# A Mamba-style mixer and an FFN on one core: SiLU of the channels by tanh with a last step on VectorE, SiLU of the gates one tile at a time straight from PSUM

### Which function is being tuned?

```python
proj = hidden_states @ W_in.T
u, gate = jnp.split(proj, 2, axis=-1)
x = jnp.transpose(u, (0, 2, 1))
x = conv_general_dilated(x, conv_w[:, None, :], (1,), padding=[(K - 1, 0)], feature_group_count=D, ...)
u = jax.nn.silu(jnp.transpose(x, (0, 2, 1)) + conv_b)
ssm_p = u @ Wx.T
dt, Bm, Cm = jnp.split(ssm_p, [R, R + N], axis=-1)
dt, Bm, Cm = _rmsnorm(dt, dt_ln_w), _rmsnorm(Bm, b_ln_w), _rmsnorm(Cm, c_ln_w)
delta = jax.nn.softplus(dt @ Wdt.T + dt_bias)

def step(state, xs):
    d_t, B_t, C_t, u_t = xs
    state = jnp.exp(d_t[..., None] * A) * state + (d_t * u_t)[..., None] * B_t[:, None, :]
    return (state, jnp.einsum('bdn,bn->bd', state, C_t))
...
y = jnp.swapaxes(ys, 0, 1) + u * D_param
y = y * jax.nn.silu(gate)
return y @ W_out.T
```

### What does the change do?

For u tiles, the Silu instruction is replaced by x/2 * (1 + tanh(x/2)). The convolution weights and biases are halved once on VectorE after they are loaded (taps). u_tap writes to a scratch tile and u_conv works there; ScalarE writes the Tanh of it back into the product's PSUM bank, and a new VectorE instruction makes (tanh + 1) * scratch into the channel tile. The bank and the scratch tile are held until then, and tiles go one by one, where four went together. The wait for the old readers of the channel tile (o_mm of the sequence two before) moves from u_tap to this last step. For gate tiles the copy is left out: ScalarE's Silu reads the bank and writes the scratch tile, one tile at a time. The durations given to the scheduler change with it, and so the order of the instructions of all engines is worked out anew. What is left out of the diff only renames waits for u_silu and g_silu.

```diff
@@ -43,7 +43,6 @@
 UNITS = [(b, g, n) for b in range(NSEQ) for g in range(NG) for n in range(N)]
 PER_SEQ = NG * N
 BANKS, SCRATCH, RAW, SPLIT = 3, 4, 4, 4
-U_SILU = 4
 DECAYS, TURNED, DRIVES = 3, 2, 3
 GATES_BEFORE = (4, 12, 12, 4)
 
@@ -61,11 +60,6 @@
     if UNITS[s][2] == 0:
         return [(("first", (s, tt)), ("first", (s, tt)))]
     return [(("add", (s, tt)), ("add", (s, tt))), (("scale", (s, tt)), ("sum", (s, tt)))]
-
-
-def u_done(b, j):
-
-    return "u_silu", (b, j | (U_SILU - 1))
 
 
 def norm_stage(name, s, tt):
@@ -261,29 +255,24 @@
 
     def u_job(b, j, due):
         key = (b, j)
-        split_product("u_mm", key, j, due, [], [])
-        put("ACT", due + 3, 0.69, "u_tap", key, [("u_mm", (b, j, HT - 1)), ("consts", 0)] + (
-            [("o_mm", (b - 2, h, DT - 1)) for h in range(HT)] if b > 1 else []))
-        put("DVE", due + 3.5, 2.18, "u_conv", key, [("u_tap", key)], give=[("bank", ("u_mm", key))])
-        if j % U_SILU == U_SILU - 1:
-
-            put("ACT", due + 4, 0.6 * U_SILU + (2.55 if b else 0.0), "u_silu", key, [("u_conv", (b, i)) for i in range(j - U_SILU + 1, j + 1)])
+        split_product("u_mm", key, j, due, [], [("scratch", ("u", key))])
+        put("ACT", due + 3, 0.69, "u_tap", key, [("u_mm", (b, j, HT - 1)), ("taps", 0)])
+        put("DVE", due + 3.5, 2.18, "u_conv", key, [("u_tap", key)])
+        put("ACT", due + 4, 0.53, "u_tanh", key, [("u_conv", key)])
+        put("DVE", due + 4.5, 0.585, "u_silu", key, [("u_tanh", key)] + ([("o_mm", (b - 2, h, DT - 1)) for h in range(HT)] if b > 1 else []),
+            give=[("bank", ("u_mm", key)), ("scratch", ("u", key))])
         return 8 * 0.69
 
     def g_job(b, j, due):
         key = (b, j)
         late = [("delta_mm", (0, 0, GT - 1))] if b == 0 and j < GATES_BEFORE[0] else []
         split_product("g_mm", key, DT + j, due, late, [("scratch", ("g", key))])
-        put("ACT", due + 3, 0.5, "g_copy", key, [("g_mm", (b, j, HT - 1))], give=[("bank", ("g_mm", key))])
-        if j % 2:
-
-            put("ACT", due + 4, 3.75, "g_silu", key, [("g_copy", (b, i)) for i in (j - 1, j)])
-            for i in (j - 1, j):
-                put("SP", due + 4, 0.35, "g_store", (b, i), [("g_silu", key)], give=[("scratch", ("g", (b, i)))], kb=256)
+        put("ACT", due + 3, 3.2, "g_silu", key, [("g_mm", (b, j, HT - 1))], give=[("bank", ("g_mm", key))])
+        put("SP", due + 4, 0.35, "g_store", key, [("g_silu", key)], give=[("scratch", ("g", key))], kb=256)
         return 8 * 0.69
 
     def ssm_job(b, due):
-        whole = [u_done(b, j) for j in range(DT)]
+        whole = [("u_silu", (b, j)) for j in range(DT)]
         if b == 0:
 
             for i in range(DT // WK):
@@ -461,6 +450,7 @@
     for i in range(2, 2 * NG):
         split_ahead((DT_TILE + i // 2, i % 2), -150 + 12 * i)
     put("SP", -188, 1.5, "consts", 0)
+    put("DVE", -180, 0.5, "taps", 0, [("consts", 0)])
     put("ACT", -30, 1.1, "lora_high", 0, [("consts", 0), ("u_mm", (0, DT // 2, 0))])
     put("DVE", -20, 1.1, "lora_rest", 0, [("lora_high", 0)])
     put("SP", -20, 0.35, "rows_load", 0, [("u_mm", (0, DT - 1, 0))], kb=2048)
...
@@ -933,7 +923,11 @@
             engine.memset(dt_rest[R:P, :].bitcast(F32), 0.0).then_inc(halves_zeroed)
             engine.memset(lora_rest[0:R, :].bitcast(F32), 0.0).then_inc(halves_zeroed)
             for _, stage, key in plan.work["DVE"]:
-                if stage == "scan":
+                if stage == "taps":
+                    e.wait_ge(const_loaded, CONSTS)
+                    engine.tensor_scalar(conv_b[:, :], conv_b[:, :], 0.5, None, ALU.mult)
+                    engine.tensor_scalar(conv_w[:, :, :], conv_w[:, :, :], 0.5, None, ALU.mult).then_inc(signal["taps"])
+                elif stage == "scan":
                     s, t = key
                     state = drive[s % DRIVES][:, t, :]
                     e.wait_ge(*done("drive", s))
@@ -950,7 +944,7 @@
                                                 ALU.mult, ALU.add).then_inc(signal["add"])
                 elif stage == "u_conv":
                     b, j = key
-                    bank, conv = banks[place["bank", ("u_mm", key)]], chan[b % 2][:, j, :]
+                    bank, conv = banks[place["bank", ("u_mm", key)]], scratch[place["scratch", ("u", key)]]
                     e.wait_ge(*done("u_tap", key))
                     for back in range(1, KC):
                         m = engine.scalar_tensor_tensor(conv[:, back:T], bank[:, 0:T - back], conv_w[:, j, KC - 1 - back:KC - back],
@@ -960,6 +954,14 @@
                             linked += 1
                             e.wait_ge(vector_chain, linked)
                     m.then_inc(signal["u_conv"])
+                elif stage == "u_silu":
+                    b, j = key
+                    conv, bank = scratch[place["scratch", ("u", key)]], banks[place["bank", ("u_mm", key)]]
+                    e.wait_ge(*done("u_tanh", key))
+                    if b > 1:
+                        for h in range(HT):
+                            e.wait_ge(*done("o_mm", (b - 2, h, DT - 1)))
+                    engine.scalar_tensor_tensor(chan[b % 2][:, j, :], bank[:, :], 1.0, conv[:, :], ALU.add, ALU.mult).then_inc(signal["u_silu"])
                 elif stage == "dt_low":
                     e.wait_ge(*done("dt_cols", key))
                     if key:
@@ -1187,33 +1189,19 @@
                     engine.activation(pair[:, 0, 0:cols], raw[place["raw", key]][:, 0:cols], ACT.Copy).then_inc(signal["w_high"])
                 elif stage == "u_tap":
                     b, j = key
+                    conv = scratch_of(("u", key))
                     e.wait_ge(*done("u_mm", (b, j, HT - 1)))
-                    e.wait_ge(const_loaded, CONSTS)
-                    if b > 1:
-                        for h in range(HT):
-                            e.wait_ge(*done("o_mm", (b - 2, h, DT - 1)))
-                    engine.activation(chan[b % 2][:, j, :], banks[place["bank", ("u_mm", key)]][:, :], ACT.Identity, bias=conv_b[:, j:j + 1],
+                    e.wait_ge(*done("taps", 0))
+                    engine.activation(conv[:, :], banks[place["bank", ("u_mm", key)]][:, :], ACT.Identity, bias=conv_b[:, j:j + 1],
                                       scale=conv_w[:, j, KC - 1:KC]).then_inc(signal["u_tap"])
-                elif stage == "u_silu":
-                    b, j = key
-                    tiles = range(j - U_SILU + 1, j + 1)
-                    for i in tiles:
-                        e.wait_ge(*done("u_conv", (b, i)))
-                    for i in tiles:
-                        m = engine.activation(chan[b % 2][:, i, :], chan[b % 2][:, i, :], ACT.Silu)
-                    m.then_inc(signal["u_silu"])
-                elif stage == "g_copy":
-                    gate = scratch_of(("g", key))
-                    e.wait_ge(*done("g_mm", (*key, HT - 1)))
-                    engine.activation(gate[:, :], banks[place["bank", ("g_mm", key)]][:, :], ACT.Copy).then_inc(signal["g_copy"])
+                elif stage == "u_tanh":
+                    e.wait_ge(*done("u_conv", key))
+                    engine.activation(banks[place["bank", ("u_mm", key)]][:, :], scratch[place["scratch", ("u", key)]][:, :], ACT.Tanh).then_inc(signal["u_tanh"])
                 elif stage == "g_silu":
                     b, j = key
-                    e.wait_ge(*done("g_copy", (b, j - 1)))
-                    e.wait_ge(*done("g_copy", (b, j)))
-                    for i in (j - 1, j):
-                        gate = scratch[place["scratch", ("g", (b, i))]]
-                        m = engine.activation(gate[:, :], gate[:, :], ACT.Silu)
-                    m.then_inc(signal["g_silu"])
+                    gate = scratch_of(("g", key))
+                    e.wait_ge(*done("g_mm", (b, j, HT - 1)))
+                    engine.activation(gate[:, :], banks[place["bank", ("g_mm", key)]][:, :], ACT.Silu).then_inc(signal["g_silu"])
                 elif stage == "ssm_square":
                     if before["scratch", ("twice", key)] is not None:
                         e.wait_ge(*done(*before["scratch", ("twice", key)]))
...
```

More of the change, by code:

```diff
@@ L482, in make_plan @@
                 put("POOL", q - 8.5, 2.48, "du", (b, g, half), [("softplus", (b, g, half))] + ([("du", (b, g, 0))] if half else []) +
-                    [u_done(b, g * GT + t) for t in (2 * half, 2 * half + 1)] + ([("drive", s - 1)] if s else []))
+                    [("u_silu", (b, g * GT + t)) for t in (2 * half, 2 * half + 1)] + ([("drive", s - 1)] if s else []))
             for half in range(2 if g else 0):
@@ L756, in _ @@
                     i = place["scratch", ("g", key)]
-                    e.wait_ge(*done("g_silu", (key[0], key[1] | 1)))
+                    e.wait_ge(*done("g_silu", key))
                     engine.dma_start(gates_dram[key], scratch[i][:, :]).then_inc(gate_stored[i], 16)
@@ L881, in _ @@
                         for k in range(tt * WK, (tt + 1) * WK):
```

(4 more changed lines are left out.)

### What did one profiled run look like?

One profiled execution on the slowest core, in us unless ns is written; L12 is line 12 of the kernel. 1 busy time (PEld: TensorE's weight loads), 2 busy tenths in 40 slices (PEclk: granted clock), 3 DMA queues, 4 the chain that ended last, 5 costly groups with the idle time before them and its releaser, 6 DMA issues.

```text
span 2291.6 us, 30738 instructions
## 1 busy us (share of the span) xinstructions
PE 2088.6 (91%) x10560; PEld 1552.2 (68%) x10560; DVE 1990.7 (87%) x2386; ACT 1484.5 (65%) x2202; POOL 1788.0 (78%) x759
## 2 busy tenths in 40 slices
PE   8989689999989799999999979989999998989987
PEld 6867467777565577778765557768865567765555
DVE  4448999898999999999999999999989997999532
ACT  4478667778666776776876575756775668565321
POOL 4379889988998999777999989876778996788300
PEclk9989899999999899999999989999999999998998
DMA  5467566664333357654554324555453345452213
GB/s 157 134 228 252 182 221 232 209 220 139 92 104 95 125 180 258 204 188 149 168 156 118 104 83 138 190 202 184 144 167 100 103 133 163 142 176 86 75 56 128
DMA packets 153515, 354.30 MB, mean 155 GB/s; under 512 B 17872, under 2 KB 28240, under 8 KB 153360
## 3 DMA queue, kind: packets, MB, share of 16 engines
q1 hardware_dynamic: 153360, 352.35, 48.6%
HBM read 283.43 MB, written 68.85 MB: 154 GB/s over the span
## 4 chain that ended last, share of the span: by engine, by line
PE 31%; DVE 18%; issue 5%; ACT 5%; POOL 2%; DMA 0%; DVEq 0%; ACTq 0%; POOLq 0%
DVE drive L941 10%; PE state_t L801 8%; PE bank L851 7%; DVE y_acc L949 4%; PE bank L830 4%; PE bank L828 4%; PE bank L829 4%; PE bank L801 1%; DVE channels L956 1%; ACT decay L1147 1%; PE decay L851 1%; DVE ln_stats L1016 1%; POOL drive L1331 1%; ACT L1147 1%; ACT rows L1262 1%
## 5 line engine op out<-in xcount | busy, mean ns | idle before, releaser
L1331 POOL TENSOR_TENSOR drive<-delta_u,b_bcast 128x2048 f32<-128x2048 f32 x256 | 1172.0, 4580 | 123.7 <-PE state_t L801 119.4
L941 DVE TENSOR_TENSOR_SCAN drive<-decay,drive 128x512 f32<-128x512 f32 x1024 | 1195.4, 1211 | 68.9 <-ACT decay L1147 44.8
L1147 ACT ACTIVATE decay<-delta,a_sb 128x512 f32<-128x512 f32 x1024 | 694.1, 688 | 413.0 <-DVE drive L941 408.0
L801 PEld LDWEIGHTS state_t<-identity,drive 128*128 128x128 f32 x4096 | 489.6, 145 | 336.5 <-DVE drive L941 149.2
L801 PE MATMUL state_t<-identity,drive 128*128 128x128 f32 x4096 | 595.1, 284 | 125.8 <-DVE drive L941 96.2
L949 DVE SCALAR_TENSOR_TENSOR y_acc<-state_t,c_rows,y_acc 128x512 f32<-128x512 f32 x721 | 514.9, 742 | 42.2 <-PE state_t L801 37.1
L828 PE MATMUL bank<-cols_high,w_split 128*128 128x512 f32 (+1 forms) x1264 | 531.1, 420 | 17.0 <-POOL w_split L1356 8.8
L830 PE MATMUL bank<-cols_high,w_split 128*128 128x512 f32 (+1 forms) x1264 | 500.0, 396 | 0.0
L829 PE MATMUL bank<-cols_low,w_split 128*128 128x512 f32 (+1 forms) x1264 | 497.6, 394 | 0.0
L851 PE MATMUL bank<-channels,w_raw 128*128 128x512 f32 x944 | 449.1, 599 | 2.6 <-DVE rows L1003 1.3
L1336 POOL TENSOR_TENSOR y_acc<-y_acc,scaled 128x512 f32<-128x512 f32 x239 | 306.6, 1283 | 116.5 <-ACT scaled L1167 116.1
(11 more groups left out here) (152 smaller groups left out, 1366.2 us busy)
## 6 DMA issues: line engine op xcount, KB each, us to landing
w_split<-w_split SPq DMA_DIRECT2D x288, 512.0 KB, 4.0
b_bcast<-b_rows SPq DMA_DIRECT2D x256, 256.0 KB, 3.5
w_raw<-in_w_out SPq DMA_DIRECT2D x128, 256.0 KB, 3.0
w_raw<-in_w_in SPq DMA_DIRECT2D x96, 256.0 KB, 4.3
gates<-scratch SPq DMA_DIRECT2D x64, 256.0 KB, 3.9
scratch<-gates SPq DMA_DIRECT2D x64, 256.0 KB, 4.6
rows<-in_x_rows SPq DMA_DIRECT2D x4, 2048.0 KB, 9.2
out<-rows SPq DMA_DIRECT2D x16, 512.0 KB, 5.7
```

What stands on the lines that cost most here:

```text
L801: last = engine.transpose(bank[0:tile.shape[1], i * P:(i + 1) * P], tile, identity[:, :])
L941: engine.tensor_tensor_scan(state, decay[(GT * s + t) % DECAYS][:, :], state, 0.0, ALU.mult, ALU.add).then_inc(signal["scan"])
L1147: engine.activation(decay[i % DECAYS][:, :], delta[:, g % 2, t, :], ACT.Exp, scale=a_sb[:, j, n:n + 1]).then_inc(signal["decay"])
L1331: engine.tensor_tensor(drive[key % DRIVES][:, :, :], du[:, :, :], row, ALU.mult).then_inc(signal["drive"])
```

### How long did it take before?

| | before |
|---|---|
| median of 3 runs | 2293.98 us (2293.51 to 2294.01) |
| profiled execution's own time | 2293.51 us |
| span of the profile | 2291.6 us |
| TensorE busy | 2088.6 us (91%) |
| VectorE busy | 1990.7 us (87%) |
| GpSimd busy | 1788.0 us (78%) |
| ScalarE busy | 1484.5 us (65%) |
| TensorE clock granted, mean | 0.961 |
| y_acc additions on VectorE / by ScalarE and GpSimd | 721 / 239 |

### What happened to the run time?

Run time went up by 1.1%.

| | before | after |
|---|---|---|
| median | 2293.74 us (4 runs) | 2319.80 us (4 runs, 2312.91 to 2321.61) |
| ratio | 1 | 1.0110, 95% interval 1.0095 to 1.0126 |
| span of the profile | 2291.6 us | 2318.9 us |
| profiled execution's own time | 2293.51 us | 2320.73 us |
| VectorE busy / idle in the span | 1990.7 / 300.9 us | 2026.6 / 292.3 us |

What follows compares the result with a forecast made beforehand. Beside the scans it took VectorE to set the pace, with TensorE close behind. Terms: 18 us of added VectorE work left, ScalarE near 0, minus 6, plus 2, made 14 us slower, 2308 us, range 2284 to 2338.

Steps and rivals of the forecast that it cites:

- 64 new VectorE instructions of which 48 fall where VectorE has no room: One added VectorE instruction per u tile: 47 us in all, 36 us of it beside the scans, where VectorE is full.
- The price of the step: Each new VectorE instruction on a u tile was to take 0.74 us, like others of its kind and size.
- The first 16 fall into idle time: In the first 115 us VectorE is busy for only 49.6 us, so the first sequence's 16 new instructions cost no time.
- Half comes back by moving additions: The scheduler sends some y_acc additions to ScalarE and GpSimd, returning half of VectorE's 36 us and leaving 18 us.
- ScalarE's extra work costs about nothing: Copies and u Silus go, Tanhs and gate loads come: some 14 us more on ScalarE, which has room; near 0.
- Longer stops of ScalarE gone, 6 us given back: Waits moved off u_tap and missing ScalarE stops of 2.4 us and more for four Silus give back 6 us.
- Banks held longer, 2 us: Banks held through Tanh and new step for u, load and Silu for gates, three banks to share: 2 us added.
- The other side, 2284 us by additions moved and spread work: Additions move nearly all to GpSimd and ScalarE; even ScalarE work shortens decay-scan waits: 2284 us; chance of faster 0.22.

### Why was the prediction right in its direction, and where its steps failed?

The prediction was 2308 us, 14 us slower, in a range of 2284 to 2338 us; the kernel took 2319.8 us, 26 us slower. The cause it named, 64 new VectorE instructions of which 48 fall where VectorE has no room, is the largest that the runs with the order kept show. The sum came out 12 us too low: it took off 18 us that the scheduler would give back, and it put the gates' new form at next to nothing. The change has two parts, called here the u part (SiLU of the channels by tanh, with its last step on VectorE) and the gate part (Silu on one gate tile at a time, straight from PSUM, without a copy).

**Main cause.** SiLU by tanh puts one more VectorE instruction on each u tile, 0.676 us each and 43.3 us in all, 32 us of it beside the scans, where VectorE is busy for over 92% of the time (477.4 of 518.0 us in sequence 0). With one such instruction per u tile (0.691 us) added to the kernel before, all orders kept, the kernel took 31 us more (2326.8 us), 10 to 11 us in each of the three sequences that have u tiles beside their scans and nothing in the one that has none. With 47.6 us of VectorE work taken out of the kernel after, in its order, a little more than the new step had added, 16 of the 26 us came back (2303.5 us). So the added VectorE work is shown as a cause in both orders, but its price hangs on the order: 31 us in the old one, 16 us in the new one. Some 10 us stay without it; they belong to the order and the gate part, which the runs don't separate. They show in sequence 0, whose stretch took 518.0 us before and 532.5 us after: it still took 530.1 us with that VectorE work gone (in an execution 5.5 us slower than the median), and 535.3 us with the gate part alone. It stays open why the gate part alone, in an order of its own, cost more (22 us) than the u part alone in its own (13 us).

**A rival that no run holds still: TensorE's clock.** TensorE was busy for 2103.6 us with the same 10560 matmuls that had taken 2088.6, at a mean granted clock of 0.952 for 0.961 (1 is full speed). Executions of one kernel differ in this way too: thirteen of the kernel before on one chip go from 2290.7 us at 0.964 to 2299.4 us at 0.957, and those of the kernel after from 2312.9 us at 0.957 to 2321.6 us at 0.952. At 0.957 the two kernels are 14 to 18 us apart, so some 8 to 12 of the 26 us (an estimate from these few executions) go along with the lower clock. Whether it is a cause, or TensorE's clock is lower because it waits more often, no run tells. The 31 us of the added instruction aren't of this kind: at a clock of 0.962 that kernel took 2324.0 us and the kernel before 2291.1 and 2291.5 us.

- **The price of the step: right.** Predicted 0.74 us from instructions of the kind, measured 0.676; 48 of them make 32 us, for a predicted 36.
- **The first 16 fall into idle time: right.** The stretch ahead of the first scan went from 140.8 to 138.7 us. In its first 115 us VectorE had been busy for only 49.6 us.
- **Half comes back by moving additions: wrong.** The prediction took 18 us off because the scheduler could send additions into y_acc, which take one VectorE instruction or one of ScalarE and one of GpSimd, the second way. It moved 3 of 721, worth 2 us. With the u part alone it moved 11, and that kernel was 13 us slower where its VectorE work beside the scans is 32 us: there something did come back, some 8 us of it as additions moved. With the gate part alone it went the other way (735 additions on VectorE), which may be why so few moved in the whole change. Room on an engine in the profile isn't yet an order that uses it.
- **ScalarE's extra work costs about nothing: right for the added loads, wrong for the gate part as a whole.** The count was near (14 us more predicted, 20.4 measured; 36 more loads), and Tanh beside Exp was right: 3 loads for 64 Tanhs. The Trainium skill, "ScalarE: Activation LUTs", section "Table sets: the hidden batching unit", lists tanh in the set of exp, and the trace agrees. But the gate part alone, with VectorE's work hardly changed, cost 22 us (2317.6 us). It wasn't the loads: Tanh in place of the gates' Silu, in the same orders, takes 60 loads from the kernel before and 114 from the one with the gate part, and gives 12 us in both, so the 22 us between them stay. It wasn't the bank held through the Silu either, as far as another order lets one tell: with the copies kept, which free the bank early, the lone Silus took 2315.7 us. What remains is how the instructions are laid out around single stops of ScalarE; this was reached by exclusion.
- **Longer stops of ScalarE gone, 6 us given back: not shown.** No run takes out the moved waits or the single tiles by themselves. The u part alone cost 13 us where one more instruction per u tile in the old order cost 31; 8 of these 18 us are additions moved, and what is left holds this term together with the new order.
- **Banks held longer, 2 us: small, but not resolved.** In the kernel after, TensorE's weight loads waited 0.3 us for banks held by the new step and 1.8 us for those held by the gates' Silu; before the change it was 1.8 us for those held by the convolution taps and 2.5 us for those held by the gate copies. With and without the copy that frees the bank early, the kernels with lone Silus lie 2 us apart, but in two orders, which can differ by more.
- **The other side, 2284 us by additions moved and spread work: it didn't occur.** The additions stayed. One part did become shorter: the last sequence, without u tiles, took 469.2 us for 477.0. But another order of the old work had already brought it to 472.8 us, and the u part alone, with its gates unchanged, to 470.8, so this isn't shown to come from the spread work.

With 2 us in place of the 18, the sum of the prediction would be 32 - 2 - 6 + 2 = 26 us, the measured loss. That is luck as much as insight, as the gate part's 22 us aren't in it and the 6 us aren't shown.

The parts don't add up either: 13 us for the u part, 22 us for the gate part, 26 us for both. Each of the kernels has its own order, and the order alone, with a handful of additions on another engine, moved the kernel before by 8 us (2303.7 us); another order of the kernel after took 2316.0 us, 4 us less and hardly clear of noise. Differences of this size between two arbitrary orders are no evidence for a mechanism; the runs with the order kept are.

### What carries over to other kernels?

On a kernel with a fixed, generated order, price a change in two terms: the work that it adds to the fullest engine, counted only in the stretches where that engine is full, and the new order, which in one try moved the time by 8 us here, where the predicted difference was 14. To learn what a change costs, put its work into the old order (here an instruction that changes nothing, 31 us) and take it out of the new one (16 us): the two figures, and how far apart they lie, say more than the change itself. Don't count on a scheduler to move work to an engine with room, unless the changed program's instruction counts show that it did.

### What did the runs show of the hardware that was not expected?

A switch of the table cost ScalarE the load and no more. In the kernel after, a lone Silu between a copy, a decay and a softplus (timeline of ScalarE, start and duration in us):

```profile
1275.29 0.69 ACT L1149 ACTIVATE decay<-delta,a_sb 128x512 f32<-128x512 f32 x1
1276.00 1.28 ACT L1204 ACT_TABLE_LOAD   x1
1277.29 0.60 ACT L1204 ACTIVATE scratch<-bank 128x512 f32<-128x512 f32 x1
1277.91 1.28 ACT L1237 ACT_TABLE_LOAD   x1
1279.20 1.27 ACT L1237 ACTIVATE delta<-bank,dt_bias_sb 128x512 f32<-128x512 f32 x2
1280.49 1.28 ACT L1149 ACT_TABLE_LOAD   x1
```

The load starts 0.02 us after the decay has ended, and the Silu 0.01 us after the load. The group of the loads back to Exp has as little before it, 1.7 us of idle time for 94 loads:

```profile
L1149 ACT ACT_TABLE_LOAD x94 | 120.6, 1283 | 1.7
```

The Trainium skill, "ScalarE: Activation LUTs", section "What ACT_TABLE_LOAD costs", gives 1283 ns for the load, which the trace shows, and another 1.38 us of drain for each switch, which it doesn't: here a switch took 1.31 us from the end of the decay to the start of the Silu.

And loads on an engine that is busy for 65% of the time weren't free, nor priced by their length: Tanh in place of the gates' Silu took 78 us of ScalarE's time out of the kernel before and 147 us out of the one with the gate part alone, and gave 12 us in both. One VectorE instruction per u tile, 44 us in all, cost 31 us in one order of the instructions, while taking out 48 us of such work gave 16 us in another.
